# Windowed attention in a feed of slots: probabilities normalised before the product with the values, outputs written feature by feature

**Trace summary.** One profiled execution on the slowest core, in us unless ns is written; L12 is line 12 of the kernel. 1 busy time (PEld: TensorE's weight loads), 2 busy tenths in 40 slices (PEclk: granted clock), 3 DMA queues, 4 the chain that ended last, 5 costly groups with the idle time before them and its releaser, 6 DMA issues.

```text
span 4025.5 us, 166527 instructions
## 1 busy us (share of the span) xinstructions
PE 3718.3 (92%) x68864; PEld 2418.3 (60%) x68864; DVE 2873.8 (71%) x4194; ACT 2837.4 (70%) x4629; POOL 2597.6 (65%) x1946
## 2 busy tenths in 40 slices
PE   6989968999999999999999999999999999999997
PEld 2444426666666666666666666666666666666664
DVE  5666536777777777777777777777777777777774
ACT  3666656777777777677777777777677777777774
POOL 3212127776787777777776867667777777777672
PEclk6999978999999999999999999999999999999998
DMA  0000016555555555555555555555555555555553
GB/s 30 2 3 3 3 49 179 159 163 154 165 160 160 162 150 161 160 156 164 156 160 152 172 156 159 155 148 168 152 168 157 155 159 165 160 160 161 149 155 97
DMA packets 371435, 548.41 MB, mean 136 GB/s; under 512 B 57696, under 2 KB 268256, under 8 KB 370272
## 3 DMA queue, kind: packets, MB, share of 16 engines
q1 hardware_dynamic: 370272, 537.37, 46.7%
q10 hardware_dynamic: 384, 0.00, 0.0%
HBM read 21.50 MB, written 4.19 MB: 6 GB/s over the span
## 4 chain that ended last, share of the span: by engine, by line
PE 45%; DVE 14%; issue 7%; DMA 6%; ACT 5%; SPq 5%; POOL 3%; DVEq 0%; POOLq 0%; ACTq 0%
PE s_psum L1396 7%; PE ov_psum L1426 5%; DVE qk_t L1588 4%; PE ow_psum L1449 4%; PE qk_psum L1488 3%; SPq L998 3%; PE t_psum L1437 3%; PE ov_psum L1375 3%; PE qk_psum L1499 3%; DMA swapped<-xn 3%; DMA v_sh<-v_in 3%; DVE z L1573 2%; PE qk_psum L1340 2%; PE qk_psum L1342 2%; PE qk_psum L1341 2%
## 5 line engine op out<-in xcount | busy, mean ns | idle before, releaser
L1117 POOL TENSOR_TENSOR swapped<-swapped,rope 128x512 f32<-128x512 f32 x768 | 1124.8, 1485 | 872.1 <-DMA swapped<-xn 861.5
L1588 DVE SCALAR_TENSOR_TENSOR qk_t<-norms,z 128x1024 f32<-128x1024 f32 x384 | 615.3, 1602 | 12.8 <-DMA norms<-rnx 9.0
L1213 ACT ACTIVATE v_in<-t_psum 128x512 f32<-128x512 f32 x384 | 228.2, 594 | 508.2 <-PE t_psum L1364 508.1
L1123 POOL TENSOR_TENSOR z<-z,swapped 128x512 f32<-128x512 f32 x384 | 581.7, 1515 | 0.0
L1595 DVE TENSOR_REDUCE mx<-s_psum 128x8 f32<-128x512 f32 x384 | 265.6, 692 | 370.0 <-PE s_psum L1396 365.3
L1125 POOL TENSOR_TENSOR z<-z,swapped 128x512 f32<-128x512 f32 x384 | 516.7, 1345 | 0.0
L1573 DVE TENSOR_TENSOR z<-qk_psum,rope 128x1024 f32<-128x1024 f32 x384 | 466.3, 1214 | 2.7 <-ACT xn L1178 2.4
L1426 PEld LDWEIGHTS ov_psum<-v_sh,pT 64*32 64x32 f32 x12288 | 324.6, 106 | 204.4 <-issue 204.0
L1178 ACT ACTIVATE xn<-qk_psum 128x1024 f32<-128x1024 f32 x384 | 391.9, 1021 | 72.6 <-PE qk_psum L1342 69.0
L1426 PE MATMUL ov_psum<-v_sh,pT 64*32 64x65 f32 x12288 | 382.6, 220 | 41.3 <-DMA v_sh<-v_in 18.4
L1183 ACT ACTIVATE ln_std<-xn 128x1024 f32<-128x1024 f32 x384 | 407.2, 1061 | 12.2
(11 more groups left out here) (157 smaller groups left out, 8060.2 us busy)
## 6 DMA issues: line engine op xcount, KB each, us to landing
swapped<-xn SPq DMA_DIRECT2D x768, 256.0 KB
norms<-rnx SPq DMA_DIRECT2D x1536, 128.0 KB
v_sh<-v_in SPq DMA_DIRECT2D x384, 195.0 KB
v_sh<-v_in SPq DMA_DIRECT2D x288, 65.0 KB
stage<-in_w_qkv SPq DMA_DIRECT2D x68, 128.0 KB
ln_x<-xres SPq DMA_DIRECT2D x48, 128.0 KB
ln_x<-xres SPq DMA_DIRECT2D x48, 127.8 KB
w_o<-in_w_o SPq DMA_DIRECT2D x12, 256.0 KB, 3.3
```

Of the source, the lines that this page charges most:

```text
L1117: pool.tensor_tensor(x, x, rope[:, q, 1, :], ALU.mult).then_inc(other_ready, 1)
L1123: pool.tensor_tensor(z[:, k, 0, :], z[:, k, 0, :], swapped[:, k, 0, :], ALU.add).then_inc(z_ready, 1)
L1588: dve.scalar_tensor_tensor(qk_t[:, k, :, WIN:WIN + S], rnb[:, k, :, :], RN_CLAMP, z[:, k, :, :], ALU.max, ALU.mult).then_inc(qk_ready, 1)
```

**Starting point.**

- time, median of 3 runs: 4021.91 us (4016.03 to 4031.3)
- the profiled execution's own time: 4027.31 us
- its span in the profile: 4025.5 us
- TensorE matmul (PE) busy: 3718.3 us, 92%
- TensorE weight loads (PEld) busy: 2418.3 us, 60%
- VectorE (DVE) busy: 2873.8 us, 71%
- ScalarE (ACT) busy: 2837.4 us, 70%
- GpSimd (POOL) busy: 2597.6 us, 65%
- granted TensorE clock, mean: 0.97

**Reference program.**

```python
DIM = 128; DEPTH = 6; HEADS = 16; DIM_HEAD = 64; WINDOW = 32; INNER = 1024

def attn_layer(x, Wqkv, qs, ksc, Wo):            # x: shifted tokens
    q, k, v = split_heads(x @ Wqkv)
    q = l2norm(q) * qs;  k = l2norm(k) * ksc     # then rotated by position
    ...
    out = local_attention(q, k, v)
    return merge_heads(out) @ Wo

def local_attention(q, k, v):                    # 16 windows of 32 queries
    # each window looks at its own 32 keys and at the 32 before
    sim = jnp.einsum('bhwie,bhwje->bhwij', bq, bk2) * QK_SCALE
    sim = jnp.where(mask, -big, sim)
    attn = jax.nn.softmax(sim, -1)
    return jnp.einsum('bhwij,bhwje->bhwie', attn, bv2)

for i in range(DEPTH):
    x = attn_layer(shift_tokens(x), ...) + x
    x = ffn_layer(shift_tokens(x), ...) + x      # layer norm, W1, a * gelu(gate), W2
```

**Patch.**

- The two operands of the product with the values change their roles: `v` is the stationary operand (64 rows, 64 columns) and the transposed probabilities are the moving one (32 columns). The result has the features on partitions and lies in columns 0 to 255 of the two banks of `ov_psum`.
- The column of ones goes; VectorE sums the exponentials, takes the reciprocals and scales the probabilities ahead of their transposes (`normalise_p`), one slot earlier than the outputs were scaled.
- The outputs' transposes (`t_o`) go, and `copy_ot` reads `ov_psum`. `t_psum` has two uses per slot left.
- In the slot with the gelu, VectorE does both `copy_pt` and `copy_ot`, TensorE does `sum_squares` ahead of the transposes, and ScalarE takes the root of the norms ahead of the gelu.
- In every slot ScalarE does `copy_ot` ahead of `copy_pt`, TensorE does the output projection behind the product with the values and ahead of the transposes of the probabilities, and VectorE does `own_part` ahead of the feed-forward steps.

```diff
-        o_t = sb(part, "o_t", [128, 2, 4, WD])
-        v_in = sb(part, "v_in", [128, 2, T, HALF, WD + 1])
-        v_sh = sb(part, "v_sh", [128, 2, T, HALF, WD + 1])
-        rden = sb(part, "rden", [128, 2, 4])
+        v_in = sb(part, "v_in", [128, 2, T, HALF, WD])
+        v_sh = sb(part, "v_sh", [128, 2, T, HALF, WD])
+        den = sb(part, "den", [128, HALF])
+        rden = sb(part, "rden", [128, HALF])
...
+        def by_x(ap):
+            return ap.rearrange("p (x jj) t -> p x (jj t)", x=2)
...
                 def copy_ot(l, n):                      # ScalarE
-                    act.wait_ge(ot_done, l * U + n + 1)
-                    act.activation(flat(oT[:, n % 2, :, :]), t_psum[:, :], ACT.Copy).then_inc(ot_read, 1)
+                    act.wait_ge(pv_done, l * U + n + 1)
+                    act.activation(by_x(oT[:, n % 2, :, :]), ov_psum[:, :, 0:256], ACT.Copy).then_inc(ot_read, 1)
...
+                    if span.live(s - 4) and burst is None:
+                        copy_ot(l, s - 4)
                     for c in range(3):
                         b = span.batch(s, 5 + c)
                         if b is not None:
                             keep_gate(l, b, c)
-                    if span.live(s - 3):
+                    if span.live(s - 3) and burst is None:
                         copy_pt(l, s - 3)
                     if burst is not None:
+                        if span.live(s):
+                            for part_of in range(3):
+                                root_of(l, s, part_of)
                         act.preload_act_table_set("gelu_and_others")
                         gates(l * B + burst)
                         act.preload_act_table_set("natural_log_exp_and_others")
-                    if span.live(s):
+                    if span.live(s) and burst is None:
                         root_of(l, s, 0)
                         root_of(l, s, 1)
-                    if span.live(s - 4) and burst is None:
-                        copy_ot(l, s - 4)
-                    if span.live(s):
+                    if span.live(s) and burst is None:
                         root_of(l, s, 2)
...
                 def project_values(l, g, span):         # TensorE
-                    if span.live(g - 5):
-                        pe.wait_ge(ot_read, l * U + g - 4)
-                    elif g == 4:
-                        pe.wait_ge(pt_read, 1)
+                    if span.live(g - 4):
+                        pe.wait_ge(pt_read, l * U + g - 3)
...
                 def sum_squares(l, n, span):
-                        pe.wait_ge(o_ready, l * U + n - 3)
+                        pe.wait_ge(ot_read, l * U + n - 3)
...
                 def t_p(l, n, span):
-                    pe.wait_ge(exp_ready, l * U + n + 1)
+                    pe.wait_ge(even_ready, l * U + n + 1)
...
                 def values(l, n, span):
+                    since(pe, ot_read, l * U + n)
...
-                    for x in range(2):
-                        r = slice(64 * x, 64 * x + 64)
-                        for jj in range(2):
-                            for par in range(2):
-                                for c in range(4):
-                                    at, v_of = (WD + 1) * (2 * jj + par), (v_sh, v_in)[c % 2]
-                                    ins = nc.tensor.matmul(ov_psum[32 * c:32 * c + 32, x, at:at + WD + 1],
-                                                           pT[r, 2 * par + jj, 32 * c:32 * c + 32],
-                                                           v_of[r, hf, 2 * jj + c // 2, 2 * (hp % 4) + par, :],
-                                                           start=True, stop=True)
+                    for jj in range(2):
+                        for c in range(4):
+                            at, v_of = 128 * jj + 32 * c, (v_sh, v_in)[c % 2]
+                            for x in range(2):
+                                r = slice(64 * x, 64 * x + 64)
+                                for par in range(2):
+                                    ins = nc.tensor.matmul(ov_psum[64 * par:64 * par + 64, x, at:at + 32],
                                                            v_of[r, hf, 2 * jj + c // 2, 2 * (hp % 4) + par, :],
+                                                           pT[r, 2 * par + jj, 32 * c:32 * c + 32], start=True, stop=True)
                     ins.then_inc(pv_done, 1)
-
-                def t_o(l, n, span):
-                    ...
...
                     if span.live(s - 4):
                         values(l, s - 4, span)
+                    if not after_gelu and span.live(s - 5):
+                        out_proj(l, s - 5)
+                    if gelu and span.live(s):
+                        sum_squares(l, s, span)
                     if span.live(s - 3):
                         t_p(l, s - 3, span)
-                    if not after_gelu and span.live(s - 5):
-                        out_proj(l, s - 5)
-                    if span.live(s):
+                    if not gelu and span.live(s):
                         sum_squares(l, s, span)
-                    if span.live(s - 4):
-                        t_o(l, s - 4, span)
...
-                def outputs(l, n):                      # VectorE
-                    o = ov_psum[:, :, 0:4 * (WD + 1)].rearrange("p x (s d) -> p x s d", d=WD + 1)
+                def normalise_p(l, n):
+                    dve.wait_ge(exp_ready, l * U + n + 1)
+                    dve.tensor_reduce(den[:, :], pe_[:, :, :], AX.X, ALU.add).then_inc(den_ready, 1)
+                    dve.wait_ge(den_ready, l * U + n + 1)
+                    dve.reciprocal(rden[:, :], den[:, :]).then_inc(rden_ready, 1)
+                    dve.wait_ge(rden_ready, l * U + n + 1)
+                    dve.tensor_tensor(pe_[:, :, :], pe_[:, :, :], rden[:, :].unsqueeze(2).broadcast_to([128, HALF, 2 * WIN]),
+                                      ALU.mult).then_inc(even_ready, 1)
...
                     if span.live(s - 1):
                         newton(l, s - 1)
+                    if span.live(s - 3):
+                        normalise_p(l, s - 3)
+                    if span.batch(s, 8) is not None and span.live(s - 4):
+                        copy_ot(l, s - 4)
                     if span.live(s - 2):
                         normalise_qk(l, s - 2)
-                    if span.live(s - 4):
-                        outputs(l, s - 4)
+                    if span.batch(s, 8) is not None and span.live(s - 3):
+                        copy_pt(l, s - 3)
+                    if span.live(s):
+                        own_part(l, s)
                     ...                                 # center, keep_variance
-                    if span.live(s):
-                        own_part(l, s)
-                    if span.batch(s, 8) is not None and span.live(s - 4):
-                        copy_ot(l, s - 4)
```

More of the change, by code:

```diff
@@ L844, in program @@
         pv_done = sem("pv_done")
+        den_ready = sem("den_ready")
         rden_ready = sem("rden_ready")
-        o_ready = sem("o_ready")
-        ot_done = sem("ot_done")
+        even_ready = sem("even_ready")
         ot_read = sem("ot_read")
@@ L973, in load_out_weights @@
                 def load_out_weights(l, half):
-                    since(sp, ot_done, l * U - 3 + 4 * half)
+                    since(sp, pv_done, l * U - 2 + 4 * half)
                     alone(sp)
@@ L1013, in _ @@
                     load_chunk(0, i)
-                sp.wait_ge(part_ready, 11)
+                sp.wait_ge(part_ready, 10)
                 def slot(l, s, span):
@@ L1062, in _ @@
                 pool.memset(ln_x[:, :, 0:1], 0.0).then_inc(part_ready, 1)
-                pool.memset(v_in[:, :, :, :, WD:WD + 1], 1.0).then_inc(part_ready, 1)
                 pool.memset(v_sh[0:32, :, 0, :, :], 0.0).then_inc(part_ready, 1)
-                pool.wait_ge(part_ready, 5)
+                pool.wait_ge(part_ready, 4)
                 pool.memset(xs_hi[64:128, :, 0:1].bitcast(F32), 0.0).then_inc(part_ready, 1)
                 pool.memset(xs_lo[64:128, :, 0:1].bitcast(F32), 0.0).then_inc(part_ready, 1)
-                pool.wait_ge(part_ready, 7)
+                pool.wait_ge(part_ready, 6)
                 pool.tensor_copy(band[:, 0:64], mask_bf[:, 128:192]).then_inc(part_ready, 1)
                 pool.tensor_copy(band[:, 64:256], mask_bf[:, 128 + 256 + 64:128 + 512]).then_inc(part_ready, 1)
+                pool.wait_ge(part_ready, 8)
+                pool.memset(head_ones[0:64, 0:16], 1.0).then_inc(part_ready, 1)
                 pool.wait_ge(part_ready, 9)
-                pool.memset(head_ones[0:64, 0:16], 1.0).then_inc(part_ready, 1)
+                pool.memset(head_ones[64:128, 16:32], 1.0).then_inc(part_ready, 1)
                 pool.wait_ge(part_ready, 10)
-                pool.memset(head_ones[64:128, 16:32], 1.0).then_inc(part_ready, 1)
-                pool.wait_ge(part_ready, 11)
                 def sine_tables(l):
```

(23 more changed lines are left out.)

**Predicted.** TensorE was taken as the bound, 8.40 us of an 8.89 us slot. Its 1.1 us saving, half taken back, left 0.58 us x 384 slots = 223 us, for a forecast of 3800 us, between 3670 and 3930 us.

**Effect.** New time over old: 1.0904, so slower.

| | before | after |
|---|---|---|
| time, median of 4 runs | 4026.61 us | 4384.73 us (4379.8 to 4400.38) |
| ratio of after to before | | 1.0904, 95% interval 1.0869 to 1.094 |
| one slot, mean of 256 slots in the middle | 8.81 us | 9.73 us |
| VectorE busy in the whole execution | 2873.8 us | 3412.4 us |
| TensorE matmul busy | 3718.3 us, 92% | 3760.7 us, 86% |

The change made the kernel 9% slower. The length of a slot is the distance from one subtraction of the maximum on VectorE to the next; 0.92 us x 384 slots = 354 us is nearly the whole loss of 358 us.

What follows compares the result with a forecast made beforehand.

Steps and rivals of the forecast that it cites:

- TensorE bounds the kernel before: Whole slot before the change: TensorE was taken as the limit, busy 8.40 us of 8.89 us; VectorE had 6.58 us.
- TensorE could lose about 1.1 us per slot: TensorE, each slot: output transposes and their issue wait go, and value products get shorter, about 1.1 us less.
- The 0.3 us that was taken for fewer streamed columns: Products with the values on TensorE: 32 columns streamed instead of 65, twice the weight columns, 1.0 us becoming 0.7 us.
- the 0.66 us and 0.20 us taken for the transposes: TensorE, per slot: four output transposes removed, 0.66 us, and the issue wait of weight loads ahead of them, 0.20 us.
- VectorE grows by about 0.7 us to 7.3 us per slot: VectorE: a new sum at 0.69 us, scaling probabilities priced like the old output scaling; about 0.7 us more per slot.
- The loop from scores to scores: Scores, maximum, subtraction, exponentials, sum and product, normalisation, scores: about 7.3 us, 8 us or more with feed-forward work.
- takes back only half of the 1.1 us: Per slot: because of VectorE's new work, TensorE's 1.1 us saving was halved, so the slot falls 0.58 us to about 8.3 us.
- VectorE's wait for the scores: VectorE, per slot before the change: 0.93 us of waiting for scores, slack the forecast expected the new work to use up.
- The strongest way to the other side: Nearly full VectorE delays scores and rotated q and k; slot about 9.0 us, time near 4070 us; chance of slower 0.08.

**Why the prediction was wrong.**

The main cause: VectorE works through its list in order, and the change put the sum, the reciprocal and the product ahead of two operations that TensorE waits for, the normalisation of q and k (operands of the next scores) and the rotation by the cosines (which must read the PSUM banks before the feed-forward products may write them). With these three operations kept in full but written to a tile that nobody reads, the kernel took 4382 us in their place and 3992 us with them moved behind both, 390 us for the place alone; the whole loss against the kernel before is 358 us.

**TensorE bounds the kernel before, with 8.40 us of a slot of 8.89 us.** This fits what the runs show, apart from the slot, which is 8.81 us from start to start: with the three operations left out of the changed kernel the slot falls only to 8.60 us, with TensorE busy for 756 of 800 us.

**TensorE could lose about 1.1 us per slot.** Wrong by a factor of five. With VectorE's new work left out, the kernel took 3927 us against 4024 us, 97 us less, of which 0.21 us per slot, or 81 us, shows in the slots of the traces. The 0.3 us that was taken for fewer streamed columns did not come: the group holds TensorE for 1.07 us instead of 0.94 us from its first start to that of the next group, a matmul took 220 ns with 32 columns as with 65, and a weight load 136 ns with 64 columns instead of 106 ns with 32. "TensorE: Matmul & The Clock Gate" of the Trainium skill, section "LDWEIGHTS (loading the stationary operand)", states that the time of a weight load goes with the number of columns loaded and not with the rows; the trace agrees that it grows with the columns, but by 30 ns for 32 more and not to double, and the rows were 64 in both. And the 0.66 us and 0.20 us taken for the transposes were a busy time that overlaps the neighbours; from their first matmul to the next group's it was 0.49 us. These two distances would leave 0.36 us; where the other 0.15 us went was not traced.

**VectorE grows by about 0.7 us to 7.3 us per slot.** It went to 8.0 us (649 us in 81 slots). The sum was sized well, 0.68 us for 0.69. The product was priced after the old scaling, 0.69 us, but that one read PSUM, and this one has both operands in SBUF: it took 1.08 us in the mean, and between 2400 and 3000 us 0.69 us in the mean of 14 cases in which no GpSimd instruction ran beside it and 1.23 us in the mean of 42 in which one did. The normalisation of q and k, which also has two SBUF operands, took 1.22 us alone and 2.11 us beside GpSimd in the same stretch, and 1.89 us for 1.61 in the mean of all. It did not run beside GpSimd more often than before (in 72% of the cases after, 85% before), but each time was held up longer (2.11 us for 1.71). With another sum in the product's place, which takes 0.69 us with and without GpSimd, the kernel took 4170 us: this collision, with what it does to the normalisation behind it, is worth 215 us of the loss. "SBUF — State Buffer" of the Trainium skill, section "Who interferes with whom", states that a VectorE instruction with two SBUF inputs contends with a GpSimd instruction that reads SBUF, that one with a single SBUF input outside the two-port modes does not, and that `tensor_reduce` never does on trn2. The trace agrees in all three: the sum kept its 0.68 us, and so did the rotation, which reads PSUM and SBUF, its 1.22 us, with and without GpSimd beside them.

**The loop from scores to scores closes at about 7.3 us, so that VectorE's new work takes back only half of the 1.1 us.** This is the step that turned the sign. The loop was drawn through the scores alone, and its length was given without a sum. The forecast had feed-forward slots at 8 us or more, but did not see that their products wait for the rotation, behind the normalisation in the same row of VectorE, which had no room to come later: in a slot with up products (the half of W1 that the gelu of the gate multiplies) they already waited 0.50 us for it before, and 2.21 us after. Of every eight slots, the one with two of the three up products and the one with the down product went from 11.65 and 10.68 us to 14.60 and 13.76 us, and they hold 6.0 of the 7.4 us that eight slots lost. The loop had the exponentials in it, but not that VectorE stands idle for them (31 us in 81 slots, 1.93 us in one slot with up products) and that everything behind the three operations comes later with them. VectorE's wait for the scores, 0.93 us per slot before, was taken as used up; 0.38 us of it was left (31.0/81).

**Left out altogether: the clock.** In one slot with up products TensorE had been idle for 2.2 us and then ran the next products at a granted clock of 0.55 in the mean, so mostly at 1.2 GHz instead of 2.4 GHz: four matmuls in 3.39 us for 1.96 us. Between 2400 and 3200 us, 15 of the 20 groups of up and down products with 128 rows and columns ran at a mean granted clock under 0.8, against 2 of 23 in the kernel before and none of 24 with the work moved behind the rotation. Over 800 us the up and down products with 128 rows and columns cost (33.0 + 28.5)/10 = 6.15 us per sequence of tokens, against 23.9/11 + 21.8/11.25 = 4.1 us in the kernel before and (23.8 + 23.8)/12 = 3.97 us with VectorE's work moved behind the rotation. So 2.0 us in eight slots, or by estimate about 100 us of the loss, is the clock's in these products; no run changed the clock alone. These shares overlap (the collision feeds the wait, the wait feeds the clock) and are not to be added.

**The strongest way to the other side: a nearly full VectorE delays the scores and the rotated q and k in every slot, and the slot grows to about 9.0 us.** The mechanism was named, but its price was too low, the slot went to 9.73 us, and the loss is not in every slot. That VectorE would be nearly full was the wrong image for it. It was busy for 649 of 800 us in the slow kernel, and for more (699 of 800 us) in the run with the same work behind the rotation, which took 3992 us.

**What to carry to other kernels.**

On an engine that works in order, price new work by what stands behind it in the list and by the slot in which somebody waits for that, not by the engine's mean load: the same three operations cost 65 us behind the rotation (3992 against 3927 us without them) and 455 us in front (4382 us), in runs in which nobody waits for their result. Take an operation's price from a row with the same kinds of operands: two operands in SBUF beside a busy GpSimd made 0.69 us into 1.23 us in the mean. And of a group of small matmuls on different tiles of the array count the distance from its first start to the next group's first start, as neither its busy time nor its streamed columns said what removing or halving it would bring.

**What the runs showed of the hardware.**

When a VectorE product and a product or an addition of GpSimd, both with two operands in SBUF, meet, one is held up for long. VectorE and then GpSimd in the changed kernel:

```profile
2715.34 1.31 DVE L1601 TENSOR_TENSOR pe_<-pe_,rden 128x512 f32<-128x512 f32 x1
2716.58 0.68 DVE L1610 COPY oT<-ov_psum 128x512 f32<-128x512 f32 x1
2717.18 1.69 DVE L1583 SCALAR_TENSOR_TENSOR qk_t<-norms,z 128x1024 f32<-128x1024 f32 x1
```

```profile
2713.58 2.52 POOL L1119 TENSOR_TENSOR swapped<-swapped,rope 128x512 f32<-128x512 f32 x2 [0.81 <-DMA swapped<-xn]
2716.05 1.73 POOL L1125 TENSOR_TENSOR z<-z,swapped 128x512 f32<-128x512 f32 x1
2717.75 2.26 POOL L1127 TENSOR_TENSOR z<-z,swapped 128x512 f32<-128x512 f32 x1
```

The product starts at 2715.34 while GpSimd works until 2716.10, and ends at 2716.65, 0.55 us after that, for a length of 1.31 us where alone it takes 0.69. GpSimd's addition that starts beside it takes 1.73 us, and others 1.27 us where nothing of this kind runs beside them. So both engines lose, and the time that one holds the other up is near the rest of the other's instruction. The whole trace of the changed kernel bears this out: in the 244 cases in which the product began over 0.2 us before the end of a running GpSimd instruction, what it took above 0.69 us was that rest less 0.14 us (median; 0.138 to 0.144 us in nine cases of ten). That is close to the exclusive lock, held for the whole instruction, of which "SBUF — State Buffer" of the Trainium skill speaks in the section "SBUF: two separate sides".

The clock did not fall after every idle stretch like the one of 2.21 us ahead of the up products, behind which it was 0.55. In another slot of the changed kernel the down products followed 2.46 us of idle TensorE at a granted clock of 1.00 and took 2.82 us for six matmuls, against 2.74 us in the kernel before:

```profile
2051.20:2053.70 2.50, 2.50 (x6) 1.05 (x7) 0.97 (x2) 0.00 (x0) 1.66 (x2) 1.00 0.11 39
```
